# DMAs in place of TensorE transposes and ScalarE copies for the softmax normalisation of three query slots

**Profiler page.** The page is one execution under the profiler, slowest core; times in us unless marked ns, Lnnn a source line. Parts: engine busy times, 40 slices in busy tenths (PEclk is TensorE's granted clock), DMA queues, the critical chain, the costliest instruction groups (busy, mean ns, idle before and its releaser), DMA issues.

```text
span 311.0 us, 5100 instructions; the slowest of 8 cores (309.0 to 311.0 us)
## 1 busy us (share of the span) xinstructions
PE 295.6 (95%) x1638; PEld 233.5 (75%) x1638; DVE 231.9 (75%) x581; ACT 200.7 (65%) x417; POOL 161.1 (52%) x153
## 2 busy tenths in 40 slices
PE   8789999999999999889999999989999999999995
PEld 5567788888887876567787677657776679999994
DVE  4779799979567879867998888705457548898674
ACT  2645655454976643589758956889879965655551
POOL 2455656451454676612747766788656641451032
PEclk9999999899999999899999999999999999999999
DMA  5993514003011701003000300000000030001600
GB/s 161 280 312 105 161 61 166 28 0 138 2 68 50 153 3 52 18 1 68 1 2 1 70 0 3 0 3 0 2 0 2 11 127 2 1 2 10 146 1 19
DMA packets 11098, 17.35 MB, mean 56 GB/s; under 512 B 2048, under 2 KB 6592, under 8 KB 10816
## 3 DMA queue, kind: packets, MB, share of 16 engines
q1 hardware_dynamic: 10080, 16.58, 18.8%
q10 hardware_dynamic: 992, 0.44, 0.5%
HBM read 14.56 MB, written 0.33 MB: 48 GB/s over the span
## 4 chain that ended last, share of the span: by engine, by line
PE 70%; ACT 10%; DVE 9%; POOL 5%; issue 4%; DMA 1%; ACTq 0%; POOLq 0%; DVEq 0%
PE ps L998 7%; PE ps L999 6%; PE ps L1003 6%; PE ps L1073 6%; PE ps L1159 5%; PE ps L1161 5%; PE ps L1160 5%; PE ps L1186 5%; PE ps L1187 4%; PE ps L1217 4%; PE ps L1221 4%; PE ps L1218 4%; PE ps L1101 2%; DVE h_lo_f L862 2%; ACT probs_hi L608 2%
## 5 line engine op out<-in xcount | busy, mean ns | idle before, releaser
L515 POOL TENSOR_TENSOR probs_lo<-probs,probs_hi 128x512 fp32r<-128x512 f32 (+1 forms) x69 | 80.4, 1175 | 49.6 <-ACT probs_hi L608 29.1
L588 ACT ACTIVATE h_hi_f<-ps 128x512 fp32r<-128x512 f32 (+1 forms) x128 | 62.2, 492 | 58.8 <-PE ps L1003 58.5
L862 DVE SCALAR_TENSOR_TENSOR h_lo_f<-ps,h_hi_f 128x256 fp32r<-128x256 f32 (+1 forms) x115 | 60.8, 535 | 16.4 <-ACT h_hi_f L588 15.8
L607 ACT ACTIVATE probs<-ps 128x512 f32<-128x512 f32 x80 | 44.8, 560 | 23.7 <-PE ps L1191 11.6
L608 ACT ACTIVATE probs_hi<-ps 128x512 fp32r<-128x512 f32 x80 | 44.7, 559 | 0.0
L814 DVE CUSTOM_DVE_ANT_0 ps<-ps,mask_q 128x512 f32<-128x512 f32 (+1 forms) x64 | 39.6, 651 | 1.9 <-PE ps L1073 1.7
L1186 PE MATMUL ps<-q_both,k_twice 128*128 128x512 f32 x80 | 30.8, 384 | 1.5 <-ACT probs_hi L608 1.4
L1217 PE MATMUL ps<-probs_hi,v_hi 128*66 128x512 f32 x80 | 31.1, 389 | 0.0
L1073 PE MATMUL ps<-k_twice,q_both 128*128 128x512 f32 (+1 forms) x96 | 29.7, 384 | 0.9 <-DVE neg_max L814 0.5
L1187 PE MATMUL ps<-q_max,k_low 65*128 65x512 f32 x80 | 30.0, 375 | 0.0
L1221 PE MATMUL ps<-probs_lo,v_hi 128*66 128x512 f32 x80 | 29.9, 374 | 0.0
(11 more groups left out here) (214 smaller groups left out, 735.0 us busy)
## 6 DMA issues: line engine op xcount, KB each, us to landing
gate_all<-gate_rows SPq DMA_DIRECT2D x8, 512.0 KB, 4.3
w_later<-in_w SPq DMA_DIRECT2D x8, 256.0 KB, 7.4
q_max<-q_both SPq DMA_DIRECT2D x4, 512.0 KB, 5.9
gate_all<-gate_rows SPq DMA_DIRECT2D x8, 256.0 KB, 6.5
raw<-in_w SPq DMA_DIRECT2D x7, 256.0 KB, 7.1
w_last_f<-in_w_last SPq DMA_DIRECT2D x7, 256.0 KB, 8.4
raw<-in_wq SPq DMA_DIRECT2D x1, 512.0 KB, 4.9
shared<-in_wo SPq DMA_DIRECT2D x1, 512.0 KB, 3.7
```

The source lines that it names most:

```text
L515: ops.tensor_tensor(now.probs_lo[:, n % ATT_LAG, some], now.probs[:, n % ATT_LAG, some], now.probs_hi[:, n % ATT_RING, some].bitcast(F32), ...
L588: nc.scalar.activation(now.h_hi[c // HALVES][:, ring(m), 0:width], hidden_bank(m)[:, 0:width], ACT.Relu).then_inc(relu_done, 1)
L607: nc.scalar.activation(now.probs[:, n % ATT_LAG, some], bank[SCORE_BANKS[n % 2]][:, some], ACT.Exp, scale=SCALE)
L862: nc.vector.scalar_tensor_tensor(out=now.h_lo[c // HALVES][:, ring(m), 0:width], in0=hidden_bank(m)[:, 0:width], scalar=0.0, in1=now.h_hi[ ...
```

**Old kernel.**

| what | before |
|---|---|
| median of 3 runs | 313.03 us (312.73 to 313.35) |
| the profiled execution's own time | 312.91 us |
| its span, slowest core (all cores) | 311.0 us (309.0 to 311.0) |
| granted TensorE clock, by core | 0.990 to 1.000 |
| busy: TensorE, VectorE, ScalarE, GpSimd | 295.6, 231.9, 200.7, 161.1 us |
| chain that ended last: PE, ACT, DVE, POOL | 70%, 10%, 9%, 5% |

**Reference program.**

```python
def _L0_attn_ref(hidden_states, Wq, Wk, Wv, Wo):
    # q: 16 heads of 64, k and v: 4 heads of 64, each repeated for 4 query heads
    ...
    scores = jnp.einsum('bhqd,bhkd->bhqk', q, k) * scale
    causal = jnp.triu(jnp.full((S, S), -jnp.inf, dtype=scores.dtype), k=1)
    scores = scores + causal[None, None]
    probs = jax.nn.softmax(scores, axis=-1)
    out = jnp.einsum('bhqk,bhkd->bhqd', probs, v)
    out = out.transpose(0, 2, 1, 3).reshape(B, S, NUM_HEADS * HEAD_DIM)
    return out @ Wo.T

x = x + 0.5 * _L0_ffn_ref(_layernorm(x), ...)
x = x + _L0_attn_ref(_layernorm(x), ...)
x = x + 0.5 * _L0_ffn_ref(_layernorm(x), ...)
```

**Patch.** In slots 0 to 2 ScalarE copies all 65 rows of a unit's value bank, heads and sums, in one instruction into one of four stages, which lie in the tile that else holds gates (unused during the attention). DMAs on the SP queue place the heads in `oT` and the sums in `slot_sums` (128 partitions x 16). VectorE inverts these; a DMA stores the inverse in DRAM, and four DMAs read it back, each to 64 partitions. VectorE multiplies `oT` by it. The places of the finishing work move: the reciprocal stands at steps 13, 30 and 54, the multiply at 19, 36 and 61, and `out` at 21, 38 and 63 (before: 15, 32 and 60). Slot 3 keeps its transposes and items; VectorE's copies of its heads get places of their own.

```diff
+INVERSES = (STEP_AT + 13, STEP_AT + 30, STEP_AT + 54)
+DIVIDES = (STEP_AT + 19, STEP_AT + 36, STEP_AT + 61)
+OUTS = (STEP_AT + 21, STEP_AT + 38, STEP_AT + 63)
+TAKES = (STEP_AT + 65, STEP_AT + 67, STEP_AT + 75)
...
-        for i in range(SLOTS_Q):
-            together(FINISH[i], [("item", kind, i) for kind in ("sums", "spreadT", "spreadT2", "out")])
+        for i in range(LAST_SLOT):
+            self.place(INVERSES[i], "inverse", i)
+            self.place(DIVIDES[i], "divide", i)
+            self.place(OUTS[i], "item", "out", i)
+            self.place(TAKES[i], "take", LAST_STEP[LAST_SLOT, i])
+        together(FINISH, [("item", kind, LAST_SLOT) for kind in ("sums", "spreadT", "spreadT2", "out")])
...
-        def act_sums(act, n):
+        def act_heads(act, n):
             i, g, kt = STEPS[n]
+            u = i * KV_HEADS + g
+            src = bank[VALUE_BANKS[u % 2]]
             act.wait_ge(pv_done, n + 1)
...
+            if u >= STAGES:
+                act.wait_ge(*moved(u - STAGES))
+            elif u == 0:
+                act.wait_ge(gated_ready, HALVES * EXPERTS)
+            nc.scalar.activation(staged[:, u % STAGES, :].rearrange("e (s n t) -> e n s t", s=2, t=P),
+                                 src[0:HEAD + 1, :].rearrange("e (n s t) -> e n s t", s=2, t=P),
+                                 ACT.Copy).then_inc(heads_staged, 1)
...
+        def dve_inverse(dve, i):
+            for g in range(KV_HEADS):
+                dve.wait_ge(*moved(i * KV_HEADS + g))
+            if i >= 1:
+                dve.wait_ge(inverse_out, 16 * i)
+            nc.vector.reciprocal(inv[:], slot_sums[:]).then_inc(rows_inverted, 1)
+
+        def dve_divide(dve, i):
+            for g in range(KV_HEADS):
+                dve.wait_ge(*moved(i * KV_HEADS + g))
+            for k, wide in enumerate(wide_rows):
+                dve.wait_ge(inverse_in[k], 2 * 16 * (i + 1))
+                o = oT[:, k * PAIRS // 2:(k + 1) * PAIRS // 2, :].rearrange("p n t -> p (n t)")
+                nc.vector.tensor_tensor(o, o, wide, ALU.mult).then_inc(divided, 1)
...
+        def move_heads(sp, i, g):
+            u = i * KV_HEADS + g
+            sp.wait_ge(heads_staged, u + 1)
+            if i >= 1 and g == 0:
+                sp.wait_ge(*done("out", i - 1))
+                sp.wait_ge(rows_inverted, i)
+            block = staged[:, u % STAGES, :].rearrange("e (s m) -> e s m", s=2)
+            per_group = 2 * P // HEADS
+            for side in range(2):
+                first = side * HEAD + g * per_group
+                sp.dma_start(slot_sums[first:first + per_group, :], block[HEAD:, side, :]).then_inc(heads_moved[u % STAGES], 16)
+                sp.dma_start(oT[side * HEAD:(side + 1) * HEAD, 2 * g:2 * g + 2, :],
+                             block[0:HEAD, side, :].rearrange("e (n t) -> e n t", t=P)).then_inc(heads_moved[u % STAGES], 16)
+
+        def spread_inverse(sp, i):
+            sp.wait_ge(rows_inverted, i + 1)
+            sp.dma_start(inverse_rows[i].rearrange("(p r) -> p r", p=P), inv[:]).then_inc(inverse_out, 16)
...
+            sp.wait_ge(inverse_out, 16 * (i + 1))
+            for k, wide in enumerate(wide_rows):
+                for side in range(2):
+                    first = (side * PAIRS + k * PAIRS // 2) * P
+                    sp.dma_start(wide[side * HEAD:(side + 1) * HEAD, :],
+                                 inverse_rows[i, first:first + PAIRS // 2 * P].partition_broadcast(HEAD)).then_inc(inverse_in[k], 16)
...
-                for i in range(2, SLOTS_Q):
-                    copy_queries(sp, i)
+                for i in range(LAST_SLOT):
+                    for g in range(KV_HEADS):
+                        move_heads(sp, i, g)
+                    spread_inverse(sp, i)
+                    if i + 2 < SLOTS_Q:
+                        copy_queries(sp, i + 2)
```

More of the change, by code:

```diff
@@ L43 @@
 SUMS_AT = MAX_AT = 96
+STAGES = 4
 LAST_ITEM = 62
@@ L62 @@
 SCALE = float(HEAD) ** -0.5
+LAST_SLOT = SLOTS_Q - 1
+SPREAD_UNITS = LAST_SLOT * KV_HEADS
 HALF = P // 2
@@ L124 @@
             STEP_AT + 35, STEP_AT + 35, STEP_AT + 36, STEP_AT + 37, STEP_AT + 37, STEP_AT + 38, STEP_AT + 38, STEP_AT + 39])
[L125 to L128, removed]
+INVERSES = (STEP_AT + 13, STEP_AT + 30, STEP_AT + 54)
+DIVIDES = (STEP_AT + 19, STEP_AT + 36, STEP_AT + 61)
+OUTS = (STEP_AT + 21, STEP_AT + 38, STEP_AT + 63)
+TAKES = (STEP_AT + 65, STEP_AT + 67, STEP_AT + 75)
+FINISH = [SECOND, C2 + 4, C2 + 5, C2 + 8]
 XT = (C0 + 2, C0 + 12, C1 + 9, STEP_AT + 4, STEP_AT + 54, C2 + 16)
@@ L239, in attention @@
             self.do("values", n)
+        self.do("take", len(STEPS) - 1)
     def second_layer(self):
@@ L302, with macaron_kernel @@
     pass
-def macaron_kernel(nc, x_in, other_in, wq_in, wk_in, wv_in, wo_in, wr_in, wr_last_in, w1_in, w1_last_in, w2_in, b2_in, x_out, gate_rows):
+def macaron_kernel(nc, x_in, other_in, wq_in, wk_in, wv_in, wo_in, wr_in, wr_last_in, w1_in, w1_last_in, w2_in, b2_in, x_out, gate_rows, inverse_rows):
     plan = Plan()
@@ L383, in macaron_kernel @@
         inv_wide = sb("inv_wide", [P, HEADS, HEAD])
+        slot_sums = sb("slot_sums", [P, HEADS])
+        staged = gate_all[0:HEAD + 1, :].rearrange("p (n t) -> p n t", n=STAGES)
+        wide_rows = [t[:, 1, :].bitcast(F32) for t in (xT_hi, xT_lo)]
         now.q_max = under("q_max", [HEAD + 1, 2, HEADS, P], F32R)
-        now.sums = under("sums", [P, 2, HEADS * P])
+        now.sums = under("sums", [P, HEADS * P])
         raw = sb("raw", [P, 2 * RAW * FF])
@@ L420, in macaron_kernel @@
         sums_taken, out_taken = sem("sums_taken"), sem("out_taken")
-        inverted = sem("inverted")
+        inverted, rows_inverted = sem("inverted"), sem("rows_inverted")
+        heads_staged, heads_moved = sem("heads_staged"), [sem(f"heads_moved{n}") for n in range(STAGES)]
+        inverse_out, divided = sem("inverse_out"), sem("divided")
+        inverse_in = [sem(f"inverse_in{k}") for k in range(2)]
         TURNS = plan.turns
@@ L502, in q_heads, with sums_row, moved, bank_taken @@
             return now.q_both[x.a][rows, :, some, :].rearrange("e s h t -> e h s t")
-        def sums_row(i):
-            return now.sums[SUMS_AT:SUMS_AT + 1, i % 2, :]
+        def sums_row():
+            return now.sums[SUMS_AT:SUMS_AT + 1, :]
+        def moved(u):
+            return heads_moved[u % STAGES], 4 * 16 * (u // STAGES + 1)
+        def bank_taken(engine, u):
+            if u < SPREAD_UNITS:
+                engine.wait_ge(heads_staged, u + 1)
+            else:
+                engine.wait_ge(out_taken, u + 1 - SPREAD_UNITS)
+                engine.wait_ge(sums_taken, u + 1 - SPREAD_UNITS)
         def lower_probs(engine, ops, lowered, n):
@@ L609, in act_exp @@
                                  scale=SCALE).then_inc(exp_done, 1)
-        def act_sums(act, n):
+        def act_heads(act, n):
             i, g, kt = STEPS[n]
+            u = i * KV_HEADS + g
+            src = bank[VALUE_BANKS[u % 2]]
             act.wait_ge(pv_done, n + 1)
[L615 to L619, removed]
+            if u >= SPREAD_UNITS:
+                nc.scalar.activation(sums_row()[:, g * CHUNK:(g + 1) * CHUNK], src[HEAD:HEAD + 1, :],
+                                     ACT.Copy).then_inc(sums_taken, 1)
+                return
+            if u >= STAGES:
[5 more added lines that the diff above has]
+                                 ACT.Copy).then_inc(heads_staged, 1)
         def act_follow(act, order):
@@ L645, in act_follow @@
                 elif what == "values" and STEPS[x[0]][2] == 2 * STEPS[x[0]][0] + 1:
-                    act_sums(act, *x)
-                    if STEPS[x[0]][0] < SLOTS_Q - 1:
-                        take_values(act, *x)
+                    act_heads(act, *x)
         def tiles_normed(k, t):
@@ L816, in dve_read @@
             elif x.kind == "sums":
-                if x.a >= 1:
-                    dve.wait_ge(*done("spreadT2", x.a - 1))
+                dve.wait_ge(inverse_out, 16 * LAST_SLOT)
                 nc.vector.reciprocal(inv[:], src[:, 0:HEADS]).then_inc(free, 1)
@@ L825, in dve_read @@
             elif x.kind in ("spreadT", "spreadT2"):
-                dve.wait_ge(out_taken, KV_HEADS * (x.a + 1))
+                dve.wait_ge(out_taken, KV_HEADS)
                 first = 0 if x.kind == "spreadT" else PAIRS // 2
@@ L884, in dve_gated, with take_values @@
                                            op1=ALU.mult).then_inc(gated_ready, 1)
-        def take_values(engine, n):
+        def take_values(dve, n):
             i, g, kt = STEPS[n]
-            engine.wait_ge(pv_done, n + 1)
-            if i >= 1 and g == 0:
-                engine.wait_ge(*done("out", i - 1))
+            dve.wait_ge(pv_done, n + 1)
+            if g == 0:
+                dve.wait_ge(*done("out", i - 1))
             src = bank[VALUE_BANKS[(i * KV_HEADS + g) % 2]][0:HEAD, :].rearrange("e (n s t) -> e n s t", s=2, t=P)
             for side in range(2):
```

(48 more changed lines are left out.)

**Forecast.** TensorE was taken to bound the stage of slots 0 to 2. Its 5.85 us plus ScalarE's 0.75 minus a 1.5 us discount gave 5.1 us, so 308.0 us from 313.0, between 305.8 and 311.6 us.

**After the run.** The kernel now needs 2.5% less time.

| what | before | after |
|---|---|---|
| median | 313.11 us | 305.20 us (304.69 to 305.55) |
| ratio to before | | 0.9749, 95% interval 0.9733 to 0.9764 |
| spans of the cores | 309.0 to 311.0 us | 301.6 to 303.3 us |

The account below looks back on a forecast made before the run.

Parts of the forecast that it names:

- The main cause: Slots 0 to 2: two TensorE blocks leave each slot, 1.08 and 0.87 us on the chain, 3 x 1.95 = 5.85 us saved.
- The discount of 1.5 us: VectorE, at 82% of the window, comes closer to setting the pace without the TensorE work; about 1.5 us is lost.
- ScalarE's relief: One 65-row copy, estimated at 0.6 us, replaces 1.35 us of copies: 0.75 us a unit, on the chain once, at 139.5 us.
- The transfers: New and mostly hidden: 9.3 us from reciprocal to multiply, against 8.6 us for a small store and the spread.
- the way to a slower kernel: VectorE waits 3 us for moved sums before each of three reciprocals: about 316 us; chance of slower by over 0.2%: 0.12.

**Why the prediction was wrong in size.**

Stretches below are the median lengths over the eight cores between the starts of TensorE's score products of two of the 80 steps.

**The main cause was the forecast one.** TensorE set the pace in slots 0 to 2, and the change took the 16 + 8 transposes of each of the three slots out of its queue. The forecast had 3 x 1.95 = 5.85 us for them. With such blocks put back on constant data the kernel took 311.95 us, 6.3 us more than the changed one (305.2 us), which is 80% of the 7.9 us gained. Some 0.6 us of the 6.3 us are not the blocks' own: on five of the eight cores VectorE stood for a late transfer of heads, and on the three where it did not, the three slots cost 5.66 us.

**The discount of 1.5 us was wrong.** The step read: with the TensorE work gone, VectorE comes closer to setting the pace, so 1.5 us are lost. VectorE did come closer, from 16.5 to 18.1 of 20 us in the window from 160 to 180 us, but nothing was lost by it there: the stretches with the blocks shrank by 1.92, 2.22 and 1.94 us, against 1.95 us of TensorE work each. The worry was not idle, though: the margin is thin at slot 0. With VectorE's widening copy of the inverse put back the kernel took 309.08 us, 3.2 us more: at slot 0 the copy took 1.45 to 1.70 us beside a GpSimd subtraction (0.71 to 0.74 us before the change), TensorE stood 1.63 us for VectorE, and on half of the cores its clock then fell as well. A busy share was turned into a loss without asking what stood last at each step; at the places in question TensorE still did.

**ScalarE's relief was counted at one place and not at two.** The forecast had 0.75 us, once, at a unit's copies at 139.5 us. That place came as forecast: the chain leads from it to a TensorE product between steps 9 and 10, and steps 9 to 12 shrank by 0.76 us. The place that it left out is steps 46 to 52, 1.09 us shorter: 1.85 us in place of 0.75 us. There a unit's whole relief counts, which is 1.08 us from start to start and not the 0.75 us of the durations. The window from 200 to 220 us, with ScalarE at 18.45 us and TensorE at 18.95 us, had shown this place, and the forecast named it and then left it out of the sum. Two copies a unit that stay on their partitions brought back 0.54 us at the later place and 0.09 us at the earlier (306.53 us in all); two of which one changes row 64 to row 96 and one rows 0 to 63 to rows 64 to 127 brought back 1.16 and 0.88 us (309.02 us). The second pair adds 0.63 us more a unit, 0.21 us of it by its length and the rest by the overlap that it and the copy ahead of it lose.

**The transfers: hidden, as forecast, but the new operand is not free.** The forecast had the transfers mostly hidden, with a stand of VectorE of 3 us before each reciprocal as the way to a slower kernel. It stood 0.44 to 0.56 us at slot 0 and at most 0.31 us at the others, and never before a multiply. What the forecast did not have is that the inverse is now read from SBUF and not from a PSUM bank. One multiply took 1.77 us beside a running GpSimd subtraction, where none took over 0.69 us before, and the stretch of steps 55 to 64, with the projection of slot 2, is 0.71 us longer. That the operand is the reason is read from the traces; the projection's place moved too, and no run separates the two. With both the TensorE blocks and partition-changing copies back, the kernel was 314.96 us, 0.5% slower than the one before: the gain is in what the change takes from TensorE and ScalarE, and no gain of its moved places shows.

**The sum as measured**, over steps 9 to 79: 6.08 us at the TensorE blocks (of which 5.85 us are their own length), 1.85 us at ScalarE's two places and 0.71 us lost at the last projection, 7.24 us with rounding. Of the 7.9 us in the medians another 0.2 us lie behind step 79 (59.92 to 59.72 us); the remaining 0.5 us lie before step 9 or outside the span and were not settled. Of the 2.8 us between the forecast gain of 5.1 us and the measured one, the discount is 1.5 us and ScalarE's term 1.1 us; TensorE's surplus (0.2 us) and these last 0.7 us add, and the projection takes 0.7 us off. Without the discount alone, the forecast would have been 306.4 us, still inside the stated range: this step alone does not explain a time below it.

**What to carry to other kernels.**

Where one engine is busy without a gap and stands on the chain of waits, count what is taken out of its queue in full, and subtract only for a stretch in which another engine's wait is seen to end last. Price an engine's instructions from start to start, not by their durations: overlap with the neighbours was worth 0.33 us of 1.08 us here, nearly as much as one 64-row copy (0.38 us). When work goes from TensorE to DMAs, look at where the consumer now reads, for an operand that moves from PSUM to SBUF can collide with GpSimd, as the multiply of 1.77 us did here.

**What the runs showed of the hardware.**

- ScalarE copies out of PSUM overlap the instruction behind them by about 0.1 us when input and output are on the same partitions (0.59 us long, next start after 0.48 us). Copies that change partitions (row 64 to 96, rows 0 to 63 to 64 to 127) overlap neither neighbour: 0.63 us to the next start for the copy ahead, 0.60 us for a copy 0.59 us long. The page "ScalarE: Activation LUTs" of the Trainium skill (section "What ACT_TABLE_LOAD costs") gives an overlap of about 93 ns for instructions back to back; the trace agrees with it for those that keep their partitions, and not for the others. That the partitions are the reason is inferred from these cases; the two kinds put back also differ in the rows and the length of the first copy (1x512 against 64x256), and in the order.
- A VectorE multiply of 128x512 with both inputs in SBUF took 0.68 us alone or when it started before the GpSimd subtraction, and 1.23 to 1.77 us beside one that was running; with one input in PSUM it took 0.67 to 0.69 us on every core. A widening copy of 128x1024 took from 0.69 us to 1.70 us, the latter beside a running subtraction.
- With VectorE's copy put back TensorE stood 1.63 to 1.64 us at full clock on all eight cores. On the slowest, the two windows of 2 us behind it were granted 0.51 and 0.64, and three more cores fell to 0.50 to 0.59; the other four stayed at 1.00. In the changed kernel, which does not stand there, the window from 140 to 160 us was granted 1.00.
- A transfer of 64 KB from SBUF to SBUF landed 2.0 us after its issue in the changed kernel. At the same place it took 3.2 to 4.0 us on five of eight cores once the TensorE blocks were back; the cause is open.
